# Two balanced-assignment stages rebuilt, with matmuls that nothing reads ahead of their first transposes

**Trace summary.** One profiled execution on the slowest core, in us unless ns is written; L12 is line 12 of the kernel. 1 busy time (PEld: TensorE's weight loads), 2 busy tenths in 40 slices (PEclk: granted clock), 3 DMA queues, 4 the chain that ended last, 5 costly groups with the idle time before them and its releaser, 6 DMA issues. The chain is left out here.

```text
span 1797.8 us, 27846 instructions
## 1 busy us (share of the span) xinstructions
PE 1468.8 (82%) x7384; PEld 1028.8 (57%) x7384; DVE 1097.1 (61%) x3130; ACT 987.5 (55%) x2084; POOL 954.4 (53%) x949
## 2 busy tenths in 40 slices
PE   2166479994258395899999999999999999999976
PEld 2044348783135353567667667667676676676653
DVE  6685487867587277656545745655565565456237
ACT  0054215552054242576767767767677667677744
POOL 1023226673013233476767767767767767677844
PEclk9987779996565686999999999999999999999969
DMA  3312200001402201100100010010001001001000
GB/s 89 50 39 70 89 1 1 1 1 39 73 24 67 63 1 29 28 14 14 28 20 15 19 26 15 14 25 21 11 22 27 14 13 27 20 7 24 1 14 24
DMA packets 45025, 48.63 MB, mean 27 GB/s; under 512 B 7008, under 2 KB 31360, under 8 KB 44800
## 3 DMA queue, kind: packets, MB, share of 16 engines
q1 hardware_dynamic: 42880, 43.41, 10.1%
q0 software_dynamic: 2048, 4.20, 0.8%
HBM read 25.16 MB, written 5.51 MB: 17 GB/s over the span
## 5 line engine op out<-in xcount | busy, mean ns | idle before, releaser
L321 POOL TENSOR_TENSOR a_pl<-a_probs,a_ph 128x512 fp32r<-128x512 f32 (+3 forms) x640 | 707.5, 1123 | 325.7 <-ACT a_probs L444 309.3
L438 ACT ACTIVATE a_ph<-a_s 128x512 fp32r<-128x512 f32 (+3 forms) x640 | 343.2, 536 | 268.0 <-PE a_s L523 152.2
L597 DVE TENSOR_REDUCE a_part_max<-a_s 128x1 f32<-128x512 f32 (+2 forms) x628 | 363.1, 606 | 129.3 <-PE a_s L499 85.8
L444 ACT ACTIVATE a_probs<-a_s 128x512 f32<-128x512 f32 (+3 forms) x640 | 341.3, 533 | 0.0
L538 PE MATMUL a_o<-a_ph,a_vh 128*65 128x512 f32 (+3 forms) x640 | 259.7, 406 | 18.0 <-ACT a_ph L438 15.7
L499 PE MATMUL a_s<-a_k_lh,a_q_hh 128*128 128x512 f32 (+2 forms) x628 | 233.0, 415 | 9.4 <-DVE a_part_max L597 4.7
L522 PE MATMUL a_s<-a_q_hh,a_k_lh 128*128 128x512 f32 (+3 forms) x640 | 235.0, 367 | 2.3 <-DMA a_q_lm<-a_max_row 2.3
L523 PE MATMUL a_s<-a_q_lm,a_k_h 128*128 128x512 f32 (+3 forms) x640 | 236.7, 370 | 0.0
L545 PE MATMUL a_o<-a_pl,a_vh 128*65 128x512 f32 (+3 forms) x640 | 231.8, 362 | 0.8 <-POOL a_pl L321 0.7
L540 PE MATMUL a_o<-a_ph,a_vl 128*64 128x512 f32 (+3 forms) x640 | 230.7, 360 | 0.0
L522 PEld LDWEIGHTS a_s<-a_q_hh,a_k_lh 128*128 128x128 f32 x640 | 121.8, 190 | 48.6 <-issue 2.6
(11 more groups left out here) (430 smaller groups left out, 2634.4 us busy)
## 6 DMA issues: line engine op xcount, KB each, us to landing
a_k_h<-a_k_lh SPq DMA_DIRECT2D x64, 128.0 KB, 2.2
a_q_hh<-a_q_hh SPq DMA_DIRECT2D x64, 128.0 KB, 2.3
f0a_w<-w SPq DMA_DIRECT2D x16, 256.0 KB, 3.0
f0b_w<-w SPq DMA_DIRECT2D x16, 256.0 KB, 3.0
a_table<-rot_table SPq DMA_DIRECT2D x1, 2048.0 KB, 8.2
f0a_keys<-f0a_keys_dram SPq DMA_DIRECT2D x16, 112.0 KB, 6.4
f0b_keys<-f0b_keys_dram SPq DMA_DIRECT2D x16, 112.0 KB, 6.4
f0a_nrm_dram<-f0a_nrm SPq DMA_DIRECT2D x1, 1024.0 KB, 4.5
```

The source lines that it names most:

```text
L321: engine.tensor_tensor(pl[n % AHEAD][:, 0:width], probs[n % AHEAD][:, 0:width], ph[n % AHEAD][:, 0:width].bitcast(F32), ALU.subtract)\
L438: act.activation(ph[n % AHEAD][:, 0:width], s2[n % 2][:, 0:width], ACT.Exp, scale=SCALE).then_inc(ph_ready, 1)
L444: act.activation(probs[n % AHEAD][:, 0:width], s2[n % 2][:, 0:width], ACT.Exp, scale=SCALE).then_inc(exp_done, 1)
L597: dve.reduce_max(part_max[:, t, c:c + 1], bank[:, 0:width], AX.X).then_inc(max_done, 1)
```

**Old kernel.**

| | us |
|---|---|
| median of 3 runs (lowest, highest) | 1799.78 (1798.38, 1802.01) |
| the profiled execution's own time | 1799.51 |
| its span in the profile | 1797.8 |
| first VectorE operation of f0a, rotary, f0b, f1a | 7.77, 198.97, 426.02, 617.59 |
| copy of the first expert's keys (L1768) in f0a, f0b | 49.01, 467.09 |
| TensorE busy in the span | 1468.8 (82%) |
| VectorE busy in the span | 1097.1 (61%) |

**Task.**

```python
x = x + 0.5 * _L0_ffn_ref(_layernorm(x), centroids, ln_g, ln_b, w1, b1, w2, b2)
x = x + _L0_attn_ref(_layernorm(x), Wq, Wk, Wv, Wo)
x = x + 0.5 * _L0_ffn_ref(_layernorm(x), centroids, ln_g, ln_b, w1, b1, w2, b2)
...
def _L0_ffn_ref(x, centroids, ln_g, ln_b, w1, b1, w2, b2):      # E = 8 experts, C = T // E = 256 tokens each
    feat = x.reshape(-1, D)
    norm = layer_norm(feat, ln_g, ln_b)
    scores = norm @ centroids.T
    for e in range(E):                                          # each expert takes the C best tokens still free
        s = where(taken, -inf, scores[:, e])
        _, idx = top_k(s, C)
        taken = taken.at[idx].set(True)
    routed = feat[sort_by_expert].reshape(E, C, D)
    h = gelu(layer_norm(routed, ln_g, ln_b) @ w1 + b1) @ w2 + b2
    out = routed + h                                            # put back in token order
```

**Change tried.** The balanced stage is rebuilt. The constants of the selection are made once, in the load stage, and kept for both stages; the load of x is cut into four parts, which f0a waits for itself. One set of statistics serves both normalizations; gain and shift are applied by ScalarE when the transposed tiles leave PSUM; half of the first normalization goes into the residual by a scale and a bias for each token, on ScalarE. The keys no longer go through DRAM: they are repeated along the free axis and spread over the lanes by matmuls with the identity, the first expert's ahead of the rounds and the others' between counts of the first three experts. The last expert's list is found in halves on ScalarE and VectorE. The results come back in four transfers, each added by itself. On TensorE, 44 matmuls (f0a) or 22 (f0b) of 512 columns, whose results nothing reads, stand ahead of the first transposes.

```diff
 def load_stage(nc, sh, x_dram):
+            for i in range(X_PARTS):
+                sp.dma_start(sh.x[:, i * per:(i + 1) * per], tiles[:, i * per:(i + 1) * per])\
+                  .then_inc(sh.x_loaded[i], 16)
+        @block.vector
+            dve.wait_ge(consts, 7)
+            made_shape(dve.tensor_copy(lane_all[:], lane[:]))
...
+            for s in range(SLOT_TILES):
+                made_shape(dve.tensor_scalar(sel.place[:, s:s + 1], lane_all[:], -1.0, -(s * P + 0.5), ALU.mult, ALU.add))
+                made_shape(dve.tensor_scalar(sel.slot[:, s:s + 1], lane_all[:], 1.0, s * P + 0.5, ALU.mult, ALU.add))
...
 def balanced_stage(...):
+        key_bank = [turn[1], hp[1]]
+        WARM = {True: 44, False: 22}
+        USES_IN = {0: {0: 1, 2: 2, 5: 3}, 1: {0: 4, 2: 5}, 2: {0: 6, 2: 7}}
...
         @block.sync
-            sp.wait_ge(key_out, 1)
-            sp.dma_start(keys_dram.rearrange("h r p -> r h p"), half_t[:]).then_inc(key_stored, 16)
-            sp.wait_ge(key_stored, 16)
-            by_group = keys_dram.rearrange("h (e t) p -> h e (t p)", e=E)
-            for g in range(G):
...
-                sp.dma_start(keys[gs, :, 0], by_group[:, 0, ts].partition_broadcast(RADIX)).then_inc(key_loaded[0], 16)
-            for h in range(2):
-                for g in range(G):
...
-                    sp.dma_start(keys[gs, h, 1:], by_group[h, 1:, ts].partition_broadcast(RADIX))\
-                      .then_inc(key_loaded[1], 16)
...
-            sp.dma_start(back[:], y_dram.rearrange("(t p) d -> p t d", p=P)).then_inc(y_back, 16)
+            for g in range(T // PER):
+                gs = slice(g * PER, (g + 1) * PER)
+                sp.dma_start(back[:, gs], tiles[:, gs]).then_inc(y_back[g], 16)
...
         @block.scalar
+                act.activation(nt[:, g * BANK:(g + 1) * BANK], turn[g % 2][:], ACT.Identity, scale=gain[:, 0:1],
+                               bias=shift[:, 0:1]).then_inc(nt_ready, 1)
+            def keep_keys(e):
+                act.wait_ge(spread_key, e + 1)
...
+                act.activation(keys[:, :, e, :], key_bank[e % 2][:].rearrange("p (h t) -> p h t", h=2), ACT.Copy)\
+                   .then_inc(keys_ready, 1)
+            def widen_keys(e):
...
+            def find_last():
+                act.wait_ge(token_ready, E - 1)
+                act.wait_ge(upto_ready, E)
+                act.activation(sign[0][:, 0:N // 2], upto[:, 0:N // 2], ACT.Sign, bias=place[:, 0:1],
+                               accum_out=half_balance[:, 0:1]).then_inc(last_signed, 1)
...
+            def keep_residual():
+                act.wait_ge(keep_ready, 2)
+                for t in range(T):
+                    mul = act.activation(sh.x[:, t, :], sh.x[:, t, :], ACT.Identity, scale=keep[:, t:t + 1],
+                                         bias=lift[:, t:t + 1])
...
         @block.tensor
-            pe.wait_ge(loaded, 48)
+            for _ in range(WARM[first]):
+                pe.matmul(hp[1][:], sh.identb[:], pick_group[:, 0:PER, :].rearrange("p g m -> p (g m)"), start=True,
+                          stop=True)
...
+            def spread_keys(e):
+                pe.wait_ge(widened, e + 1)
+                if e >= 2:
+                    pe.wait_ge(keys_ready, e - 1)
+                    pe.wait_ge(chain, 1)
+                bank = key_bank[e % 2]
+                for h in range(2):
+                    for j in range(PAIR):
+                        mm = pe.matmul(bank[:, (h * PAIR + j) * P:(h * PAIR + j + 1) * P], lanes[e % 2][:, h, j, :],
+                                       sh.ident[:], start=True, stop=True)
+                mm.then_inc(spread_key, 1)
+            spread_keys(0)
             def count(e, r):
...
+                    if known(e) and r in USES_IN.get(e, {}):
+                        spread_keys(USES_IN[e][r])
...
         @block.vector
-            norm_vector(dve, norm, sh.x)
-            standardize(dve, norm, u, sh.x, u_ready)
-            dve.wait_ge(u_ready, T)
-            norm_vector(dve, norm2, u)
-            standardize(dve, norm2, nrm, u, std2)
...
-                dve.tensor_tensor(nrm[:, ts], nrm[:, ts], gain[:].unsqueeze(1).broadcast_to([P, PER, P]), ALU.mult)\
-                   .then_inc(gained, 1)
...
+                dve.bn_stats(stats[:, t, :], sh.x[:, t, :]).then_inc(stats_done, 1)
...
+                dve.bn_aggr(moments[:, t, :], stats[:, t, :]).then_inc(stats_done, 1)
...
+            dve.tensor_scalar(var[:, 0, :], moments[:, :, 1], 1.0 + EPS, EPS * EPS, ALU.mult, ALU.add)
+            dve.tensor_scalar(var[:, 1, :], moments[:, :, 1], EPS, None, ALU.add).then_inc(var_ready, 1)
+            dve.wait_ge(std_ready, 1)
+            dve.reciprocal(rstd[:], std[:]).then_inc(rstd_ready, 1)
...
+                dve.tensor_scalar(nrm[:, t, :], sh.x[:, t, :], moments[:, t, 0:1], rstd[:, 0, t:t + 1],
+                                  ALU.subtract, ALU.mult).then_inc(nrm_ready, 1)
...
-            dve.scalar_tensor_tensor(out=sh.x[:], in0=u[:], scalar=0.5, in1=sh.x[:], op0=ALU.mult, op1=ALU.add)\
-               .then_inc(half_added, 1)
...
-            dve.wait_ge(key_loaded[0], 16 * G)
+            dve.tensor_copy(lanes[0][:].rearrange("p h j (g r) -> p (h j g) r", r=RADIX), wide_half(0))\
+               .then_inc(widened, 1)
...
+            dve.tensor_scalar(sign[1][:, N // 2:], upto[:, N // 2:], sel.slot[:, 1:2], 0.0, ALU.is_lt, ALU.add,
+                              accum_out=half_found[:, 0:1]).then_inc(last_counted, 1)
...
-            dve.scalar_tensor_tensor(out=sh.x[:], in0=back[:], scalar=0.5, in1=sh.x[:], op0=ALU.mult, op1=ALU.add)\
-               .then_inc(half_added, 1)
+            for g in range(T // PER):
+                gs = slice(g * PER, (g + 1) * PER)
+                dve.wait_ge(y_back[g], 16)
+                dve.scalar_tensor_tensor(out=sh.x[:, gs], in0=back[:, gs], scalar=0.5, in1=sh.x[:, gs], op0=ALU.mult,
+                                         op1=ALU.add).then_inc(x_done, 1)
```

More of the change, by code:

```diff
@@ L18 @@
 MASKED = -1e30
+EXPERTS = 8
+SLOT_TILES = 2
+RADIX = 16
+GROUPS = P // RADIX
+HALF = 1 << 16
+STEPS = [HALF // RADIX ** (i + 1) for i in range(4)]
+ROUNDS = 2 * len(STEPS)
+X_PARTS = 4
 LOWEST = -3e38
@@ L32, in __init__ @@
         self.mask_kq = ctx.enter_context(nc.sbuf_tensor("mask_kq", [P, P], BF16))
+        self.select = Select(nc, ctx, tokens)
+        self.x_loaded = [nc.alloc_semaphore(f"x_loaded{i}") for i in range(X_PARTS)]
+class Select:
+    def __init__(self, nc, ctx, tokens):
+        sb = lambda name, shape, dt=F32: ctx.enter_context(nc.sbuf_tensor("sel_" + name, shape, dt))
+        self.weight = sb("weight", [P, ROUNDS, RADIX + 1])
+        self.cand0 = sb("cand0", [P, 2])
+        self.move = sb("move", [P, ROUNDS])
+        self.pick = sb("pick", [P, RADIX + 1], BF16)
+        self.before = sb("before", [P, P], BF16)
+        self.minus_before = sb("minus_before", [P, P], BF16)
+        self.minus_every = sb("minus_every", [P, P], BF16)
+        self.pick_group = sb("pick_group", [P, GROUPS, P], BF16)
+        self.place = sb("place", [P, SLOT_TILES])
+        self.slot = sb("slot", [P, SLOT_TILES])
+        self.ones = sb("ones", [P, tokens // GROUPS])
+        self.full = sb("full", [P, 1])
 def load_stage(nc, sh, x_dram):
+    sel = sh.select
     with nc.cleanup_on_exit(), ExitStack() as ctx:
-        x_loaded = nc.alloc_semaphore("x_loaded")
+        sb = lambda name, shape, dt=F32: ctx.enter_context(nc.sbuf_tensor("load_" + name, shape, dt))
+        lane = sb("lane", [P, 1], I32)
+        lane_f = sb("lane_f", [P, 1])
+        group_i = sb("group_i", [P, 1], I32)
+        lane_all = sb("lane_all", [P, 1])
+        iota_i = sb("iota_i", [P, P], I32)
+        iota_f = sb("iota_f", [P, P])
         zeroed = nc.alloc_semaphore("zeroed")
         made = nc.alloc_semaphore("made")
+        consts = nc.alloc_semaphore("consts")
+        shapes = nc.alloc_semaphore("shapes")
         block = ctx.enter_context(nc.Block())
@@ L44, in _, with made_shape @@
         def _(sp):
-            sp.dma_start(sh.x[:], x_dram.rearrange("b (t p) d -> p (b t) d", p=P)).then_inc(x_loaded, 16)
-            sp.wait_ge(x_loaded, 16)
+            per = sh.tiles // X_PARTS
+            tiles = x_dram.rearrange("b (t p) d -> p (b t) d", p=P)
+            for i in range(X_PARTS):
+                sp.dma_start(sh.x[:, i * per:(i + 1) * per], tiles[:, i * per:(i + 1) * per])\
+                  .then_inc(sh.x_loaded[i], 16)
+        @block.vector
+        def _(dve):
+            count = 0
+            def made_shape(instruction):
+                nonlocal count
+                instruction.then_inc(shapes, 1)
+                count += 1
+                dve.wait_ge(shapes, count)
+            dve.wait_ge(consts, 7)
+            made_shape(dve.tensor_copy(lane_all[:], lane[:]))
+            made_shape(dve.tensor_single_scalar(group_i[:], lane[:], RADIX - 1, ALU.bitwise_and))
+            made_shape(dve.tensor_copy(lane_f[:], group_i[:]))
```

(213 more changed lines are left out.)

65 lines of the change are left out of this document (38 added, 27 removed).

**After the run.** Faster: a run takes 3.1% less time than it did.

The changed kernel takes 1744.39 us (median of 4 runs, 1743.51 to 1745.29) against 1800.63 beside it: 0.9689 of the time, 95% interval 0.9672 to 0.9706. That is 56 us faster; 1737 had been forecast, with a range of 1722 to 1752.

The account below looks back on a forecast made before the run. The prediction took the balanced stages to be bound by a chain through VectorE, short count matmuls and DMAs. Savings of 17.5 (f0a front), 23 (f0b front), 15.6 (key waits) and 6 (tails) sum to 62 us: 1737 us, range 1722 to 1752.

Parts of the forecast that it names:

- f0b's front: Front of the second balanced stage: takes 41.1 us before and about 18 after, so 23 us saved.
- The waits for the other keys: Balanced stages: the waits of 9.26 and 9.37 us go; less the spreading's cost, 15.6 us saved.
- The tail: End of each balanced stage: residual addition in quarters and last expert's search split with VectorE save 3 us, 6 in all.
- the wait of 10.39 for the return: Tail of the balanced stage: this wait for the returning results was to stay as it was.
- f0a's front: Front of the first balanced stage: first expert's keys copied at 31.5 us instead of 49.01, so 17.5 us saved.
- what the spreading gives back: Balanced stages: spreading matmuls put among the first counts cost an estimated 1.5 us per stage.
- The strongest doubt: Heads stage: added TensorE work lowers the granted clock later; 8% lost would be 72 us, time 1809 us; slower 0.02.

**Why the time fell by 56 us, and where the prediction missed.**

A balanced stage (f0a is the first, f0b the second) has a front, from its start to the copy of the first expert's keys, then the search rounds of eight experts, then a tail up to the next stage. The main cause of the gain is that two pieces of work no longer lie on the chain at the head of each balanced stage: the second normalization and the trip of the keys through DRAM. With the two normalizations put back alone the kernel took 1762.1 us, 17.7 more than the changed kernel's 1744.4. With the keys sent through DRAM again, alone, it took 1757.5, 13 more, and the stretches of the trace that this touches were 18.8 longer. With every idle matmul taken away it took 1744.8: the matmuls that nothing reads brought nothing in sum. In the traces the 54.6 us between the two spans divide, over both stages, into some 18 for the second normalization, 19 for the keys, 9 where ScalarE applies gain and shift, 5.7 in the tails and 0.6 for the idle matmuls; 4.5 more come from stages that nothing changed, and the load stage took 2.4 longer.

- **f0b's front, forecast 23 us shorter, was 23.6 shorter.** VectorE's single pass, the way from scores to keys without DRAM and a TensorE at full rate (its 32 transposes and scores took 6.45 us) add up as the durations said. In two other executions with the same 22 idle matmuls the scores of f0b came 1.9 later, so this close a hit is partly luck.
- **The waits for the other keys, 9.26 and 9.37, went entirely.** They came back as 9.37 and 9.97 when the keys went through DRAM again.
- **The tail, forecast 3 us shorter in each stage, was 3.0 and 2.7 shorter.** Its split was a little off: in f0a from the issue of the return to the next stage 7.70 us pass instead of 9.91, so 2.2 came from adding in quarters; the last search gave 1.1 and the layers between took 0.3 more. Nor is the sum firm: in the four other builds, which have the same tails, they take 35.3 to 36.7 us against 35.1 and 36.2 here, and 38.1 and 39.0 before. The prediction had said that the wait of 10.39 for the return stays; it fell to 7.5 in two pieces, as the first quarters land earlier.
- **The step that failed: f0a's front.** Forecast was the copy of the first keys at 31.5 us; it came at 35.34, so 13.7 instead of 17.5 were saved. Of the 3.8 missed, 2.3 lie in the 32 transposes and scores, forecast at 6 us and measured at 8.3, and 1.1 in the step from scores to copied keys, 4.62 instead of 3.5; the spreading alone is 2.05 of that. The last 0.4 come from the load stage, which took 1.15 longer than estimated and so moved the end of the 44 idle matmuls, where the transposes begin, to 22.4 instead of 22. The prediction took the full rate for granted once the 44 had run. In fact the granted clock fell from 1.00 to 0.51 at about 26.2, in the midst of the scores. Nor did the prediction weigh the faster transposes against the wait for the 44: TensorE stood in them until 6 us after the first tiles were ready. With 22 instead of 44 in f0a, the scores came 5.7 us earlier, and the kernel took 1738.3. With none, they came 3.5 earlier. Another execution with the 44 and the same front had its scores 2.7 earlier than this one, so the first of these gains is 3.0 to 5.7 and the second 0.8 to 3.5.
- **The second step that failed: what the spreading gives back.** Forecast was 1.5 us per stage. The second and third experts take 27.34 us together with the spreading and 24.5 without it, 2.8 more. The first takes 14.10, where before it took 20.74 with a wait of 9.26, so 11.48 without that: 2.6 more. Together 5.4, 3.6 times the estimate, for which the prediction showed no working. Each of the seven spreadings is eight matmul records of 2.05 us together at a granted clock of 0.50, and VectorE's round is ready for its count after about 1.
- **Not forecast: 4.5 us from stages that nothing changed.** From the end of f0b to the end of the kernel 1180.2 us passed before and 1176.0 after; in four other builds, which leave these stages alone as well, 1174.5 to 1179.0. This is probably the scatter of executions (seven runs of the kernel before lie between 1790.1 and 1800.9), but there is only one trace of the kernel before, and its 1180.2 is the longest of the six. It hid part of the two misses: they come to some 12 us, the total missed by 7, and that is luck.

So the total held because most terms were read from durations on the chain, not because each step held. The gain of 4.5 per stage from gain and shift on ScalarE is read from the 30.61 us from the start of a stage to its scores in the kernel before and the 26.11 in the run with two normalizations; no run of its own isolates it. Nor does one isolate the tails' 5.7, which are read from the two traces alone.

The strongest doubt, that the added TensorE work lowers the clock later, in the heads stage, did not come about: its granted clock stands at 0.98 to 1.00 in both traces between its first 60 and its last 20 us.

**What to carry to other kernels.**

Take the gain of a rebuilt head from the chain through it: an operation that VectorE repeats there shows in full (9.07 us in each stage), and a trip through DRAM costs what the next round waits for it (9.1 and 9.6). Filler matmuls should end when the first real work is ready: 44 that ended 5 to 6 us too late cost 0.8 to 3.5 us against none, 22 that ended in time saved 2.2 to 4.2, and 44 that ended 3.3 us too early did nothing. Work slipped between two links of a short loop is free only if it fits the gap, about 1 us here; 2.05 did not.

**What the runs showed of the hardware.**

The full rate that the idle matmuls brought in f0a lasted from about 16 to about 26 us, and it was not the same in each execution. The load of weights for each idle matmul stood 0.43 us after the last one until 15.65, and the remaining 29 took 6.14, 0.21 each:

```profile
15.65 0.15 PEld L1621 LDWEIGHTS f0a_hp<-sel_pick_group,identb 128*128 128x128 bf16 x1 [0.28 <-issue]
15.96 6.14 PEld L1621 LDWEIGHTS f0a_hp<-sel_pick_group,identb 128*128 128x128 bf16 x29 [0.17 <-issue]
```

By the Trainium skill ("TensorE: Matmul & The Clock Gate", Part 1), the throttled state is the default and activity releases it, with 1.2 and 2.4 GHz as the two rates; the two spacings agree with that. The fall is in the windows of f0a after the change (columns: length, busy time of PE, PEld, DVE, ACT and POOL, granted clock, share of DMA, GB/s):

```profile
16.00:22.00 6.00, 6.00 (x29) 2.71 (x28) 3.73 (x16) 0.00 (x0) 0.00 (x0) 1.00 0.67 207
22.00:26.00 4.00, 3.41 (x29) 3.00 (x28) 0.00 (x0) 1.82 (x3) 0.00 (x0) 1.00 0.55 159
26.00:31.00 5.00, 4.69 (x24) 4.59 (x23) 0.28 (x1) 1.18 (x2) 0.00 (x0) 0.51 0.01 3
```

TensorE was busy for 3.41 of the 4 us before the fall, with small transposes and scores, and for 4.69 of the 5 after it. The same 44 matmuls took 12.45, 11.63 and 12.18 us in three executions of kernels that begin f0a with them, and the scores came 20.57 us after the start in one and 17.87 in another whose front is the same up to there. In f0b, 22 gave 12.85, 14.70 and 14.74.

The granted clock also reads 1.00 in the first 26 us, where the first idle matmuls ran 0.43 us apart, and 1.00 in the first 40 us of the kernel without them, where the last 16 score records took 3.42 us, as long as they took in f0a after the fall. In these traces, ahead of a kernel's first change of the clock, durations tell the rate and that column does not.
